# Masking the diagonal attention tiles with a TensorE product instead of a GpSimd selection

### Which function is being tuned?

```python
scores = jnp.einsum('bhqd,bhkd->bhqk', q, k) * dh ** (-0.5)
causal = jnp.tril(jnp.ones((n, n), bool))
scores = jnp.where(causal, scores, jnp.finfo(scores.dtype).min)
attn = jax.nn.softmax(scores, axis=-1)
o = jnp.einsum('bhqk,bhkd->bhqd', attn, v)
```

### What does the change do?

The selections and their semaphore go. A key tile on the diagonal gets a third product, accumulated into the same PSUM bank ahead of the exponential: `mask_q` as weights, `ident_b` as the moving operand, over the 128 columns of the diagonal block. The values no longer wait for GpSimd.

```diff
-                def cut(s):
-                    h, c = SLOTS[s]
-                    for kt in CHUNKS[c]:
-                        lo = (kt - CHUNKS[c][0]) * P
-                        pool.wait_ge(weighed, key_no(h, c, kt) + 1)
-                        block = PT[s % 2][kt][:, lo:lo + P]
-                        last = nc.gpsimd.affine_select(out=block, in_=block, compare_op=ALU.is_ge, fill=0.0,
-                                                       base=0, pattern=[[1, P]], channel_multiplier=-1)
-                    last.then_inc(diagonals_cut, 1)
-                    pool.wait_ge(diagonals_cut, s + 1)
...
-                    cut(s)
...
-                    nc.tensor.matmul(out[:, lo:hi], K_lo[b][:, kt * P:(kt + 1) * P], QM[b][:, columns],
-                                     start=False, stop=True).then_inc(keyed, 1)
+                    last = nc.tensor.matmul(out[:, lo:hi], K_lo[b][:, kt * P:(kt + 1) * P], QM[b][:, columns],
+                                            start=False, stop=kt < first)
+                    if kt >= first:
+                        last = nc.tensor.matmul(out[:, lo:lo + P], mask_q[:, :], ident_b[:, :], start=False, stop=True)
+                    last.then_inc(keyed, 1)
...
-                    if kt == first:
-                        pe.wait_ge(diagonals_cut, s + 1)
```

More of the change, by code:

```diff
@@ L1314, in attend @@
         neg_max = [sb(f"neg_max{b}", [P, CQ]) for b in range(2)]
-        first_staged, diagonals_cut = sem("first_staged"), sem("diagonals_cut")
+        first_staged = sem("first_staged")
         rows_made, others_cleared = sem("rows_made"), sem("others_cleared")
```

### What did one profiled run look like?

The page is one execution under the profiler, slowest core; times in us unless marked ns, Lnnn a source line. Parts: engine busy times, 40 slices in busy tenths (PEclk is TensorE's granted clock), DMA queues, the critical chain, the costliest instruction groups (busy, mean ns, idle before and its releaser), DMA issues. The chain is left out here.

```text
span 896.2 us, 12251 instructions
## 1 busy us (share of the span) xinstructions
PE 774.5 (86%) x4089; PEld 620.1 (69%) x4089; DVE 491.6 (55%) x890; ACT 331.2 (37%) x706; POOL 361.2 (40%) x363
## 2 busy tenths in 40 slices
PE   4950898878786699986999999996999999999998
PEld 3630676766675478864677767775876888888886
DVE  5880677666575877748456666665335233322233
ACT  3421543333331444434454455552441312333221
POOL 1015677777772122006454555520221233443231
PEclk9985799899899799995999999998998999999999
DMA  8526798988984200001000000003030011100003
GB/s 192 193 69 176 233 325 274 302 276 279 309 248 152 96 0 1 0 0 48 1 2 15 16 17 16 16 16 110 1 86 13 1 48 47 47 14 32 0 1 115
DMA packets 53058, 84.84 MB, mean 95 GB/s; under 512 B 22875, under 2 KB 26971, under 8 KB 53008
## 3 DMA queue, kind: packets, MB, share of 16 engines
q0 software_dynamic: 12512, 41.61, 15.0%
q1 hardware_dynamic: 35102, 38.56, 13.7%
q10 hardware_dynamic: 5394, 4.03, 1.5%
HBM read 72.32 MB, written 11.87 MB: 94 GB/s over the span
## 5 line engine op out<-in xcount | busy, mean ns | idle before, releaser
L1967 DVE SCALAR_TENSOR_TENSOR X<-psum,gates,X 128x512 f32<-128x512 f32 x80 | 60.1, 751 | 146.8 <-PE psum L1999 146.8
L969 PE MATMUL psum<-G,onehot 128*128 128x260 f32 x468 | 117.6, 415 | 11.0 <-DVE G L871 11.0
L154 POOL DMA_INDIRECT G<-source_table,sources x109 | 106.0, 973 | 43.5 <-issue 39.5
L969 PEld LDWEIGHTS psum<-G,onehot 128*128 128x128 f32 x468 | 96.3, 208 | 29.4 <-DVE G L871 13.1
L1886 POOL TENSOR_TENSOR hid_lo<-hid,hid_hi 128x1024 fp32r<-128x1024 f32 (+1 forms) x24 | 48.3, 2029 | 136.5 <-ACT hid_hi L1919 136.5
L1916 ACT ACTIVATE hid<-psum,b_col 128x512 f32<-128x512 f32 (+1 forms) x48 | 29.5, 615 | 149.5 <-PE psum L1986 136.2
L1500 DVE TENSOR_REDUCE part_max<-psum 128x1 f32<-128x512 f32 (+1 forms) x112 | 61.5, 581 | 35.5 <-PE psum L1583 25.0
L1602 PE MATMUL psum<-Qs,K_hi 128*128 128x256 f32 (+3 forms) x176 | 75.6, 433 | 3.0 <-ACT PT L1467 2.7
L1583 PE MATMUL psum<-K_hi,Qs 128*128 128x512 f32 (+2 forms) x144 | 66.0, 517 | 8.5 <-DVE part_max L1500 4.7
L1618 PE MATMUL psum<-w_stage,Vs 128*128 128x512 f32 (+1 forms) x192 | 72.4, 473 | 0.1
L871 DVE TENSOR_TENSOR G<-G 128x512 f32<-128x512 f32 x109 | 68.6, 696 | 0.9 <-ACT G L913 0.9
(11 more groups left out here) (267 smaller groups left out, 1711.3 us busy)
## 6 DMA issues: line engine op xcount, KB each, us to landing
w_stage<-in_L_ffn_W_dram SPq DMA_DIRECT2D x16, 512.0 KB, 4.6
targets_row<-target_table SPq DMA_DIRECT2D x12, 416.0 KB, 11.5
held<-sums SPq DMA_DIRECT2D x13, 260.0 KB
sums<-flush SPq DMA_DIRECT2D x13, 260.0 KB, 3.8
source_table<-row SPq DMA_DIRECT2D x10, 260.0 KB, 2.1
sums<-zeros ACTq DMA_DIRECT2D x1, 2600.0 KB, 9.5
QT<-inverse_row SPq DMA_DIRECT2D x7, 320.0 KB, 3.7
out_dram<-X SPq DMA_DIRECT2D x4, 512.0 KB
```

The source lines that it names most:

```text
L154: nc.gpsimd.indirect_dma_start(G[0:ne, t, :], None, source_table, bass.IndirectOffsetOnAxis(ap=sources[0:ne, n:n + 1], axis=0)).then_inc(g ...
L969: last = nc.tensor.matmul(psN[b][i], onehot[o][0:ne, t, :], G[b][0:ne, t, i * HALF:(i + 1) * HALF], start=(t == 0), stop=(t == nt - 1))
L1967: nc.vector.scalar_tensor_tensor(X[:, t, :], psE[t % NO][:, :], gates[:, t, bass.ds(e, 1)], X[:, t, :], ALU.mult, ALU.add).then_inc(mixed, 1)
```

### What were the times without the change?

| | us |
|---|---|
| median of 3 runs | 897.32 |
| the profiled execution | 897.97 |
| its span in the trace | 896.2 |
| PE busy | 774.5 (86%) |
| DVE busy | 491.6 (55%) |
| POOL busy | 361.2 (40%) |
| ACT busy | 331.2 (37%) |

### Faster or slower?

The kernel after takes 904.65 us (median of four runs, 902.13 to 906.22) against 897.25 us before (four runs, 896.59 to 900.44). The profiled execution took 903.3 us, with a span of 901.4 us.

The account below looks back on a forecast made before the run. The prediction took TensorE to bound the kernel where the change acts: next to nothing back from GpSimd, 10.4 us for 80 masks and 1 us for later exponentials, a little absorbed, about +11 us, giving 908.5 us (range 903 to 915).

Parts of the forecast that it names:

- TensorE bounds the stage: In the attention, TensorE is the bound: busy 24.61 of 25.00 us, waiting only 2.7 us for the exponential from 425 to 600 us.
- the removal of the selection gives back nothing: On GpSimd in the attention, dropping 80 selections, ten a head, was claimed to give back next to nothing.
- the added term: On TensorE in the attention, 80 mask products were claimed to add 10.4 us, with later exponentials about +11 us.
- a price of 0.13 us: Per mask product behind the second key product: 0.04 us own place plus 0.09 us delay behind, read from the score mask.
- later exponentials: On diagonal tiles the exponential starts later by the mask and a later key product waits: 1 us over the stage.
- The way to the other side: On TensorE, mask weights load hidden, 0.04 us each, 3.2 us less 2.7: about 898 us; chance of within 0.5% was 0.11.

### Why was the prediction right in its course and too high in its sum?

The main cause is shown: 80 more products stand on TensorE, which was busy for 24.61 of 25.00 us in the attention already. A head of attention takes 25.11 us instead of 24.13, and eight heads make 8 x 0.98 = 7.8 us, where the medians differ by 7.4. With the products left out and GpSimd's selection gone as well, so that nothing is masked, a head took 24.14 us and the kernel 898.3 us; with the products added and the selection kept, a head took 25.12 us and the kernel 904.01 us, as after the change.

That TensorE bounds the stage was right. The prediction read this from those 24.61 us at the full granted clock and from only 2.7 us of waits for the exponential in 175 us.

That the removal of the selection gives back nothing was right. GpSimd was idle for long stretches, and no wait of TensorE ended with a selection; the kernel without any mask ran at the old pace.

The step that failed is the size of the added term: a price of 0.13 us was taken from one place and multiplied by 80, and 1 us was added for later exponentials, which made 11 us. Six of a head's ten masks do cost 0.11 to 0.14 us. Two, behind key products of 128 columns, cost 0.07 to 0.08, as the value products behind them lose nothing: in one of the two places it is 0.20 us from their start to the next key product with the mask and without. The last two, in a head's second group of four query tiles, cost 0.06 us together, because TensorE waits there for an exponential, and its wait shrank from 0.39 to 0.26 us. The mean is 0.098 us, and 80 times that is 7.8 us. The delay of the exponentials is real, but it is no extra: it shows at that one place of a head, where it stands in for the price of the two masks. The exponential starts 0.59 instead of 0.52 us behind the first product of its tile, which within rounding is the 0.06 us; eight heads make 0.5 us of it, inside the 7.8. TensorE's waits for the exponential fell from 2.7 to 1.8 us between 425 and 600 us.

The price itself, its own place and a delay of what comes behind, was read rightly, but the reason wasn't given. At most places it is not the columns: a mask over 32 columns instead of 128 left a head at 25.07 us, and the 0.04 us that it saved lie where TensorE waits for the exponential. What fits is the f32 weights of the products behind. Without a mask, the load for the first value product is over under a key product of 512 columns, and the load for the second starts 0.24 us behind that product's start. With a mask the first load starts with the mask and the second 0.12 us later, whether the mask has 128 columns or 32, and so 0.36 us behind the key product's start. The 0.12 us between are nearly the whole price. Behind a key product of 128 columns the second load comes 0.17 us behind it without a mask and 0.24 with one, and the price is 0.07. No run changed a weights load by itself, so this part is a reading of the traces. The Trainium skill, in "TensorE: Matmul & The Clock Gate", section "Back-to-back issue gap", says that in a stream of products the spacing is set by the product and by its weights load together; the trace agrees, with the 0.37 us from a mask's start to the product behind the two value products, which stayed when three quarters of the mask's columns went.

The way to the other side, in which a mask costs its 0.04 us alone, is ruled out for the kernel by the 24.13 and 25.11 us; something near it, 0.05 us, is what a second mask right behind the first costs.

The part of the kernel outside the attention took 687.8 us in the profile before, 685.2 after, and 687.9, 684.9, 687.4 and 690.0 in those of no mask, both masks, two products a tile and 32 columns. That doesn't go by the number of masks. Of the 2.6 us between the profiles before and after, 1.4 us lie in the stretch around the first expert, which took 38.30 us at a granted clock of 0.91 before and 36.90 us at 0.95 after, and 1.0 us lies ahead of the attention, whose first score product starts at 403.58 us instead of 404.55. Why the clock and that start differed was not tried and stays open.

### What carries over to other kernels?

Here work that a half-idle engine did behind another one's wait was free: a head took 24.13 us with ten selections on GpSimd and 24.14 without them and without any mask. Moved to the engine that bounds the stage, the same masking cost 7.8 us, though one mask cost only 0.1 us on average. Price a short product by what stands behind it in each place where it is put: the 0.13 us read at one place was too high for four masks of ten, which lie behind short key products or ahead of a wait. If a mask must go on TensorE, cutting its columns to a quarter saved almost nothing in this kernel (0.04 of 0.98 us a head), and a second short product right behind the first cost about half (0.05 us).

### What did the runs show that was not expected?

A mask with a quarter of the columns costs nearly what the full one costs (0.94 against 0.98 us for ten), while a second full one beside the first costs 0.05 us. And TensorE's share of busy time says little of the price: in a stretch of 25 us it was 24.61 us without the masks and 24.74 with them, while a head became 4% longer (25.11 / 24.13), and the weights loads' busy time in that stretch even fell from 18.02 to 17.45 us.
